# Two more embedding tables as one-hot matmuls, 16-bit ids, dense already transposed, grams in four parts

**Trace summary.** One profiled execution on the slowest core, in us unless ns is written; L12 is line 12 of the kernel. 1 busy time (PEld: TensorE's weight loads), 2 busy tenths in 40 slices (PEclk: granted clock), 3 DMA queues, 4 the chain that ended last, 5 costly groups with the idle time before them and its releaser, 6 DMA issues.

```text
span 119.3 us, 3402 instructions
## 1 busy us (share of the span) xinstructions
PE 96.1 (81%) x1473; PEld 79.2 (66%) x1474; DVE 49.9 (42%) x117; ACT 50.4 (42%) x86; POOL 78.7 (66%) x75
## 2 busy tenths in 40 slices
PE   6909999999507999999982079399969999948993
PEld 2207788888306788888661068398769999847890
DVE  4099679999990039930015000172033303005030
ACT  4046479999924249973105031036121511502212
POOL 3777878898887777986777767777677777000000
PEclk9985599999995589999999657999999999999999
DMA  1799999999999995011211212112122121000000
GB/s 54 227 261 272 246 258 246 228 212 229 229 211 219 260 238 142 25 44 44 69 52 44 66 49 62 54 49 65 51 62 54 49 65 45 22 5 5 0 0 1
DMA packets 7014, 13.46 MB, mean 113 GB/s; under 512 B 2131, under 2 KB 3155, under 8 KB 7000
## 3 DMA queue, kind: packets, MB, share of 16 engines
q1 hardware_dynamic: 4824, 8.80, 31.6%
q0 software_dynamic: 2176, 4.46, 14.2%
HBM read 13.25 MB, written 0.00 MB: 111 GB/s over the span
## 4 chain that ended last, share of the span: by engine, by line
POOL 43%; PE 35%; issue 15%; DMA 4%; ACT 1%
POOL rows L252 43%; PE h_ps L526 9%; PE gram_ps L492 8%; PE bank_ps L539 6%; PE h_ps L519 5%; PE bank_ps L478 4%; DMA rows<-tbl,index 2%; PE bank_ps L548 2%; DMA index<-ids_pt 2%; PE bank_ps L505 1%; PE bank_ps L502 0%; ACT h L305 0%; ACT zt L297 0%; ACT y L311 0%
## 5 line engine op out<-in xcount | busy, mean ns | idle before, releaser
L252 POOL DMA_INDIRECT rows<-tbl,index x68 | 77.9, 1146 | 21.7 <-issue 20.4
L393 DVE TENSOR_SCALAR onehot<-ids_bc,row_id 125x512 fp32r<-125x512 int32 x63 | 26.1, 483 | 13.2 <-PE bank_ps L463 9.7
L459 PE MATMUL bank_ps<-onehot,hi 125*128 125x512 f32 x72 | 22.0, 456 | 3.1 <-ACT hi L268 3.1
L280 ACT ACTIVATE T<-bank_ps 128x512 f32<-128x512 f32 (+1 forms) x20 | 11.2, 568 | 30.4 <-PE bank_ps L478 30.3
L463 PE MATMUL bank_ps<-onehot,lo 125*128 125x512 f32 x72 | 19.8, 422 | 0.0
L459 PEld LDWEIGHTS bank_ps<-onehot,hi 125*128 125x128 f32 x72 | 15.1, 219 | 6.6 <-ACT hi L268 3.6
L478 PE MATMUL bank_ps<-ident,rows 128*128 128x128 f32 x68 | 11.5, 293 | 9.2 <-DMA rows<-tbl,index 9.2
L409 DVE STREAM_TRANSPOSE z<-gram_ps 128x416 f32<-128x416 f32 x4 | 2.5, 618 | 38.3 <-PE gram_ps L492 38.3
L463 PEld LDWEIGHTS bank_ps<-onehot,lo 125*128 125x128 f32 x72 | 15.3, 212 | 3.6
L492 PE MATMUL gram_ps<-T 128*27 128x27 f32 x1024 | 12.8, 197 | 5.6 <-issue 5.0
L492 PEld LDWEIGHTS gram_ps<-T 128*27 128x27 f32 x1024 | 10.9, 108 | 8.0 <-issue 7.3
(11 more groups left out here) (33 smaller groups left out, 49.7 us busy)
## 6 DMA issues: line engine op xcount, KB each, us to landing
raw<-tbl SPq DMA_DIRECT2D x9, 448.0 KB
ids_bc<-ids_small SPq DMA_DIRECT2D x9, 256.0 KB, 8.8
rows<-tbl,index POOLq DMA_INDIRECT x68, 5.3
w1z<-W SPq DMA_DIRECT2D x1, 702.0 KB
w<-W SPq DMA_DIRECT2D x1, 512.0 KB
raw<-tbl SPq DMA_DIRECT2D x9, 52.0 KB
dense_sb<-dense SPq DMA_DIRECT2D x1, 256.0 KB, 8.1
w1d<-W SPq DMA_DIRECT2D x1, 256.0 KB
```

The lines of the kernel that those rows point to most:

```text
L252: nc.gpsimd.indirect_dma_start(out=rows[:, t, s - 1, :], out_offset=None, in_=tables[n], in_offset=bass.IndirectOffsetOnAxis(ap=index[:, t ...
L280: nc.scalar.activation(slot_columns(t, slots), bank_ps[:, r % RING, 0:len(slots) * P].rearrange("d (s b) -> d b s", b=P), ACT.Copy).then_i ...
L393: nc.vector.tensor_scalar(onehot[0:n, j % 2, c, :], ids_bc[0:n, j, :], row_id[0:n, c:c + 1], None, ALU.is_equal).then_inc(onehot_ready, 1)
L459: nc.tensor.matmul(bank_ps[:, r % RING, :], hi[0:n, j % 2, c * D:(c + 1) * D], onehot[0:n, j % 2, c, :], start=(c == 0), stop=False)
```

**Old kernel.**

| what | value |
|---|---|
| time, three runs | 122.41, 121.89, 119.51 us (median 121.89) |
| profiled execution: its own time, its span | 121.12 us, 119.3 us |
| mean granted TensorE clock over the span | 0.914 of full speed |
| busy: PE, PEld, DVE, ACT, POOL | 96.1, 79.2, 49.9, 50.4, 78.7 us |
| one-hot loop on TensorE | 8.8 to 55.8 us |
| DMA share, GB/s, 9.0 to 31.6 us | 1.06, 240 |
| DMA share, GB/s, 47.5 to 55.8 us | 0.12, 37 |
| granted clock, 31.6 to 36.4, 36.4 to 47.5, 47.5 to 55.8 us | 0.91, 0.73, 1.00 |
| TensorE idle for gathered rows behind the loop | 1.63 us before 64.00, 4.35 us before 69.01 |
| last gather issued, last tile's grams begin | 101.2 us, 104.05 us |

**Task.**

```python
e = jnp.stack([tbl_n[ids[:, n]] for n in range(26)], axis=1)   # 512 x 26 x 128, fp32
T = jnp.concatenate([r_dense[:, None, :], e], axis=1)          # 512 x 27 x 128
Z = jnp.einsum('bnd,bmd->bnm', T, T)                           # a 27 x 27 gram for each of 512 rows
z = Z[:, iu0, iu1]                                             # the 351 pairs above the diagonal
h = jnp.concatenate([z, r_dense], axis=1)                      # 512 x 479
h = jnp.maximum(h @ W_top1 + b_top1, 0.0)                      # 479 -> 512
h = jnp.maximum(h @ W_top2 + b_top2, 0.0)                      # 512 -> 256
y = h @ W_top3                                                 # 256 -> 1
```

**Change tried.** Two of the ten tables with 1,250 rows (padded to 1,280, ten chunks of 128) join the nine others (now padded to 1,024, eight chunks of 128), in the middle of the loop; 15 tables are gathered, with 60 indirect DMAs. The ids that are compared come as 16-bit numbers. Dense is transposed by the host, one ScalarE copy puts it into T, and layer one reads it from its own buffer. The tables' sums get four PSUM banks of their own, two tables leaving in one copy; grams and layer one use the same four banks later. The tiles' grams are cut into four parts, and layer one's three parts for the tile before go between them. Twelve warm-up matmuls become 14, and the two in the pair transposes go.

```diff
-SMALL_ROWS = 1024
-MOST_SMALL = 9
-ROWS_PER_PARTITION = 8
+SMALL_ROWS = (1024, 1280)
+MOST_WIDER = 2
-WARM_UP = 12
+WARM_UP = 14
...
+    narrow = [n for n, v in enumerate(table_rows) if padded_rows(v) == SMALL_ROWS[0]]
+    wider = [n for n, v in enumerate(table_rows) if padded_rows(v) == SMALL_ROWS[1]][:MOST_WIDER]
+    half = len(narrow) // 2
+    small = narrow[:half] + wider + narrow[half:]
     large = [n for n in range(len(table_rows)) if n not in small]
-    return large, small, [0] + [n + 1 for n in large] + [n + 1 for n in small]
+    return large, small, [n + 1 for n in large] + [0] + [n + 1 for n in small]
...
-    groups = [range(s, min(s + 4, NL + 1)) for s in range(0, NL + 1, 4)]
+    groups = [range(s, min(s + 4, NL)) for s in range(0, NL, 4)]
...
+    BEHIND_TABLE = {1: 0, 2: 1, 3: 2, 4: 3, 5: 4, 6: 5, 8: 6, 9: 7}
+    IN_GRAM = [8]
+    EARLIER = {1: [9, 10], 2: [12, 13]}
+    LATER = {1: [11], 2: []}
+    NEXT_TO_LAST, LAST = 14, 15
...
-        gram_ps = ctx.enter_context(nc.psum_tensor("gram_ps", [P, 32, 32], F32))
-        h1_ps = ctx.enter_context(nc.psum_tensor("h1_ps", [P, 2, 512], F32))
+        wide_ps = ctx.enter_context(nc.psum_tensor("wide_ps", [P, 4, 512], F32))
+        gram_ps = wide_ps[:, 0:2, :].rearrange("p a (g j) -> p (a g) j", j=32)
+        h1_ps = wide_ps[:, 2:4, :]
...
-        dense_sb = sb("dense_sb", [P, NT, D])
+        dense_sb = sb("dense_sb", [P, B])
...
-        ids_bc = sb("ids_bc", [P, NS, B], I32)
+        ids_bc = sb("ids_bc", [P, NS, B], I16)
...
-            load_ids(0)
+            load_ids(0, 1)
             load_table(0)
-            load_ids(1)
+            load_ids(1, 2)
             load_table(1)
-            sp.dma_start(dense_sb[:], dense.rearrange("(t p) d -> p t d", p=P)).then_inc(dense_in, 16)
-            for j in range(2, NS):
-                load_ids(j)
+            load_ids(2, 3)
+            load_table(2)
+            sp.dma_start(dense_sb[:], dense_t).then_inc(dense_in, 16)
+            load_ids(3, 5)
+            for j in range(RAW, NS):
                 load_table(j)
+                load_ids(min(j + 2, NS), min(j + 3, NS))
...
+            def take_small(k):
+                act.wait_ge(small_ready, min(2 * k + 2, NS))
+                s = DENSE + 1 + 2 * k
+                if 2 * k + 2 <= NS:
+                    nc.scalar.activation(T[:, :, s:s + 2], wide_ps[:, 2 * (k % 2):2 * (k % 2) + 2, :].rearrange("d s b -> d b s"),
+                                         ACT.Copy).then_inc(small_taken, 1)
+                else:
+                    for a, b in ((0, P), (P, B)):
+                        nc.scalar.activation(T[:, a:b, s], wide_ps[:, 2 * (k % 2), a:b], ACT.Copy
+                                             ).then_inc(small_taken, 1)
+            def take_dense():
+                act.wait_ge(dense_in, 16)
+                nc.scalar.activation(T[:, :, DENSE], dense_sb[:], ACT.Copy).then_inc(dense_taken, 1)
...
-                for c in range(RPP - 1):
-                    nc.vector.tensor_scalar(onehot[0:n, j % 2, c, :], ids_bc[0:n, j, :],
-                                            row_id[0:n, c:c + 1], None, ALU.is_equal).then_inc(onehot_ready, 1)
+                    dve.wait_ge(small_ready, j - 1)
+                for c in range(CHUNKS[j] - 1):
+                    nc.vector.tensor_scalar(onehot[:, j % 2, c, :], ids_bc[:, j, :],
+                                            row_id[:, kind(j), c:c + 1], None, ALU.is_equal).then_inc(onehot_ready, 1)
...
-            for t in range(NT):
+            regroup(0)
+            for t in range(1, NT):
+                relu_h1(t - 1)
                 regroup(t)
-                if 1 <= t < NT - 1:
-                    relu_h1(t - 1)
-                if t >= NT - 2:
-                    relu_h1(t)
+            relu_h1(NT - 1)
...
+            def gram(t, part):
+                if part == 0:
+                    pe.wait_ge(bank_taken, fill_of["group", (t + 1) * NG - 1] + 1)
+                    if t == 0:
+                        pe.wait_ge(dense_taken, 1)
+                        pe.wait_ge(small_taken, NP)
+                    else:
+                        pe.wait_ge(small_taken, NP + 1)
+                        pe.wait_ge(z_ready, Z_PARTS * t)
+                for g in range(8 * part, 8 * part + 8):
                     for q in range(4):
                         v = T[:, t * P + 32 * q + g, :]
                         last = nc.tensor.matmul(gram_ps[32 * q:32 * q + F, g, 0:F], v, v, start=True, stop=True)
-                last.then_inc(gram_ready, 1)
+                if part == 3:
+                    last.then_inc(gram_ready, 1)
...
-                if t == 0 and c < 2:
-                    nc.tensor.matmul(bank_ps[:, r % RING, :], warm[:, 0:P], warm[:], start=True, stop=True)
...
-                    nc.tensor.matmul(h1_sums(n), w1d[:, n * P:(n + 1) * P], T[:, t * P:(t + 1) * P, 0],
+                    nc.tensor.matmul(h1_sums(n), w1d[:, n * P:(n + 1) * P], dense_sb[:, t * P:(t + 1) * P],
...
             for j in range(NS):
                 one_hot(j)
-                if 1 <= j <= early:
-                    turn_group(j - 1)
-
+                if j in BEHIND_TABLE:
+                    turn_group(BEHIND_TABLE[j])
+            gram(0, 0)
+            gram(0, 1)
+            for n in IN_GRAM:
+                turn_group(n)
+            gram(0, 2)
+            gram(0, 3)
             layer1_dense(0)
+            for t in (1, 2):
+                gram(t, 0)
+                for c in range(ZC):
+                    turn_pairs(t - 1, c)
+                gram(t, 1)
+                layer1_pairs(t - 1, 0)
+                gram(t, 2)
+                layer1_pairs(t - 1, 1)
+                gram(t, 3)
+                layer1_pairs(t - 1, 2)
+                if t >= 2:
+                    layer3(t - 2)
+                for n in EARLIER[t]:
+                    turn_group(n)
+                for n in range(N2):
+                    layer2(t - 1, n)
+                for n in LATER[t]:
+                    turn_group(n)
+                layer1_dense(t)
+            for c in range(ZC):
+                turn_pairs(2, c)
+            layer3(1)
+            for c in range(ZC):
+                layer1_pairs(2, c)
+            turn_group(NEXT_TO_LAST)
+            for n in range(N2):
+                layer2(2, n)
+            layer1_dense(3)
+            layer3(2)
+            turn_group(LAST)
+            for part in range(4):
+                gram(3, part)
...
```

More of the change, by code:

```diff
@@ L30 @@
 BF16 = mybir.dt.bfloat16
+I16 = mybir.dt.int16
 I32 = mybir.dt.int32
@@ L59, in pair_rows, with dlrm_tower @@
     return rows
-def dlrm_tower(nc, dense, ids_pt, ids_small, tables, W1, b1, W2, b2, W3, out):
-    B, D = dense.shape
+def dlrm_tower(nc, dense_t, ids_pt, ids_small, tables, W1, b1, W2, b2, W3, out):
+    D, B = dense_t.shape
     NT = B // P
@@ L71, in dlrm_tower @@
     NL, NS = len(large), len(small)
-    RPP = ROWS_PER_PARTITION
+    CHUNKS = [tables[n].shape[0] // P for n in small]
+    MOST = max(CHUNKS)
+    DENSE = NL
     F_WIDE = (F + 3) // 4 * 4
@@ L80, in dlrm_tower @@
     assert N1 == 4 and N2 == 2
-    groups = [range(s, min(s + 4, NL + 1)) for s in range(0, NL + 1, 4)]
+    groups = [range(s, min(s + 4, NL)) for s in range(0, NL, 4)]
     NG = len(groups)
[L91 to L104, removed]
-    for t in range(NT):
[L106 to L111, removed]
-        if 1 <= t < NT - 1:
[L113 to L119, removed]
+    NP = (NS + 1) // 2
+    assert NG == 4 and NT == 4 and NS == 11
+    BEHIND_TABLE = {1: 0, 2: 1, 3: 2, 4: 3, 5: 4, 6: 5, 8: 6, 9: 7}
[3 more added lines that the diff above has]
+    NEXT_TO_LAST, LAST = 14, 15
+    fills = [("group", n) for _, n in sorted(BEHIND_TABLE.items())]
+    fills += [("group", n) for n in IN_GRAM]
+    for t in (1, 2):
+        fills += [("pairs", t - 1, c) for c in range(ZC)]
+        if t >= 2:
+            fills += [("y", t - 2)]
+        fills += [("group", n) for n in EARLIER[t]]
+        fills += [("h2", t - 1, n) for n in range(N2)]
+        fills += [("group", n) for n in LATER[t]]
+    fills += [("pairs", 2, c) for c in range(ZC)] + [("y", 1), ("group", NEXT_TO_LAST)]
+    fills += [("h2", 2, n) for n in range(N2)] + [("y", 2), ("group", LAST)]
+    fills += [("pairs", 3, c) for c in range(ZC)] + [("h2", 3, n) for n in range(N2)] + [("y", 3)]
     fill_of = {what: r for r, what in enumerate(fills)}
@@ L192, in dlrm_tower, with kind @@
         block = ctx.enter_context(nc.Block())
-        def table_rows(j):
-            return tables[small[j]].shape[0] // RPP
+        def kind(j):
+            return SMALL_ROWS.index(CHUNKS[j] * P)
         @block.sync
@@ L199, in _, with load_ids @@
             sp.dma_start(index[:], ids_pt).then_inc(index_in, 16)
-            def load_ids(j):
-                sp.dma_start(ids_bc[:, j, :], ids_small[j:j + 1, :].broadcast_to([P, B])).then_inc(ids_in[j], 16)
+            def load_ids(j, k):
```

(129 more changed lines are left out.)

149 lines of the change are left out of this document (62 added, 87 removed).

**Effect.** The kernel now needs 5.3% more time.

The changed kernel takes 127.94 us (median of four runs, 125.66 to 131.35) against 120.94 for the kernel before (119.51 to 122.41): slower, by a ratio of 1.053, 95% interval 1.035 to 1.071. The profiled executions took 121.12 and 128.74 us.

A forecast was written before the change was run, and what follows sets the result against it. No single engine bounds it: TensorE's one-hot tables until 55.8 us, VectorE barely keeping pace, then GpSimd's gathers for the early tiles. 121.9 + 9.4 - 6 - 6 - 4.4 - 2.5 + 2.5 + 2 = 117; predicted 117.0 us, range 112.5 to 122.0.

The forecast's parts named there:

- Most of the stall in the loop goes, -6 us, since the ids bring half the bytes: One-hot loop on TensorE: most of the 4.83 us wait for rows and the slow table behind it go, -6 us.
- one mean for all gathers: GpSimd's gathers, pacing the early tiles after 55.8 us: 68 take 77.9 + 21.7 us, so eight fewer free about 11.
- +9.4 us for two more tables, all on the path: One-hot loop on TensorE: two added tables of ten chunks cost 2 x 10/8 x 3.74 = +9.4 us, all on the path.
- The last regrouping loses the dense product that covered it, +2.5: Tail of the kernel: the last regrouping is no longer covered by the dense product, +2.5 us.
- Dense read from its own buffer: Layer one's dense product: a contiguous operand brings 0.12 us instead of 0.26 for each of 32 products, saving 4.4 us.
- The waits for rows behind the loop: TensorE between 62 and 69 us: two waits for rows (1.6 and 4.35 us) go, -6 us.
- forecast: near 90: GpSimd's gathers: they end near 90 us instead of 101.
- -8.4 behind the loop: Terms behind the loop: waits -6, dense -4.4, fewer groups and warm matmuls -2.5, regrouping +2.5, grams' waits and evictions +2.
- The rival named, a slower comparison of 16-bit ids: VectorE in the loop: comparisons take 0.55 us, bounding it near 66 us; end about 125 us; slower by over 2%: 0.12.

**Why the prediction was wrong.**

The prediction gave 117.0 us (112.5 to 122.0) and 0.66 for faster; the kernel takes 127.94 us against 120.94.

**The main cause.** TensorE asks for gathered rows before they are there. Dense has left the groups of rows that TensorE transposes, so behind the sixth and seventh table of the loop 19 and 23 gathers must have landed instead of 17 and 20. By the trace the 17th and 20th landed at 36.3 and 41.0 us, before TensorE was ready (37.5 and 45.7); the 19th and 23rd landed at 39.9 and 49.3. TensorE waits 7.5 us for rows in the loop instead of 4.83, and the tables behind the two longer waits take 5.0 and 5.3 us instead of 3.74, at a lower clock. So the stall and its slow tables, forecast at -6 us, came to about +3, and the loop grew from 47.0 to 58.6 us, 9.6 of it the two tables' own products.

The rows come that late because GpSimd issues the gathers slowly while VectorE works: the first 23 took 1.77 us each (1.68 in the kernel before), against 1.25 where VectorE rests. With VectorE's comparisons left out behind the first two tables the kernel took 117.8 us, 10.2 less; the same edit took 6.4 from the kernel before, so most of this price is not new, and about 4 us of it are the change's. In the longest wait a slow landing was added: the 23rd gather took 6.5 us, just behind the loads of the weights.

The second cause is the tail: with the last dense product put back behind the last grams the kernel took 124.0 us, 4.0 less. With the groups of rows behind later tables alone it took 123.0, and with both edits, which only change the order of the instructions, 119.1, beside 122.5 for the kernel before on the same chip. With those comparisons left out and the dense product put back it took 113.6, level with the kernel before without those comparisons (113.65).

**"Most of the stall in the loop goes, -6 us, since the ids bring half the bytes" was the step that failed.** The bytes did what was forecast: the DMA share from 16 to 37 us fell from 1.05 to 0.60, and the median time from issue to landing of a gather from 5.3 to 3.1 us. The old stall did go: the 15th gather, which ended it, landed 9.5 us after its issue began in the kernel before and 4.1 us in the changed one, and the wait there fell from 4.83 to 0.78 us. But the forecast did not ask when the gathers that the new order needs next would be issued, and two new waits of 2.51 and 3.64 us stood behind it. A gather takes 0.94 us while VectorE rests and 1.2 to 2.5, at times over 4, while it works. The profile before already showed it (0.94 us from 36.8 to 42.8 us, VectorE idle; 1.2 to 3.6 on either side, VectorE busy), and the forecast took one mean for all gathers.

The Trainium skill has this as a rule: "SBUF — State Buffer", section "Who interferes with whom", says that VectorE and GpSimd share a pair of ports which one instruction at a time holds, that a comparison of this kind can take it when its operands meet the conditions of a two-port mode, and that an instruction with two SBUF inputs takes it against a GpSimd instruction that reads. The trace agrees: a gather that began in a run of comparisons took 1.25 us instead of 0.94, and one that began just after a subtraction ended 0.82 us after it. The section infers that subtractions leave the making of descriptors alone; for these gathers a single subtraction made 1.94 us out of 0.94, and the measurement decides.

**"+9.4 us for two more tables, all on the path" was right as a duration, but not as a price by itself.** A table of ten chunks takes 4.8 us (26.73 to about 31.5). With 36 of the two tables' 40 matmuls left out the kernel still took 128.7 us: the waits for rows grew from 7.5 to 17.7. Two limits stood at about the same height, and removing the one that was counted showed the other. Where the rows come sooner the price shows: with the comparisons left out of both kernels (and the dense product put back), the loop is 9.1 us longer in the changed one, 49.0 against 39.9.

**"The last regrouping loses the dense product that covered it, +2.5" was the right mechanism at too small a size.** The tail from the last grams grew from 15.25 to 17.8 us although 1.5 us of products had left it, so by about 4, as much as putting them back gained. The idle stretch itself is 1.63 us; the forecast left out the granted clock, which stood at 0.56 from 114.25 to 122.07 us, near the lower of TensorE's two levels (1.2 of 2.4 GHz), so that the 24 pair products took 4.97 us instead of 2.94. Over all ten profiles these products take 4.0 to 5.3 us in the five with that idle stretch and 2.8 to 2.9 in four of the five without; the fifth, the kernel before without comparisons, took 3.49, so the stretch is not all that lowers the clock. Another such dip (0.56 from 76.4 to 84.2 us) made two of the first tile's three product groups take 2.08 us instead of 1.16.

**What was right.** Dense read from its own buffer: 8.3 to 4.3 us, forecast -4.4. The waits for rows behind the loop, 1.63 and 4.35 us, went, and the last gather ends at 93.0 us instead of 101.2 (forecast: near 90). Together the forecast gave -8.4 behind the loop; -3.6 was left, with the clock dips and TensorE's idle time between the grams as the losses that the timeline shows.

**The rival named, a slower comparison of 16-bit ids, fell too:** it takes 0.41 us as before. Its time, about 125 us, was nearer the truth, for another reason.

**Open.** How far the later groups help by fewer waits and how far by a better clock isn't settled: in their profile the waits came to 6.9 us, hardly less than 7.5, while the matmuls ran faster. Why the gathers came more slowly there (12 issued by 35 us instead of 17, beside the same work of VectorE) is not known. No run loaded the weights later, so how much of the longest wait is theirs is an estimate. Nor was it tried to make the one-hot chunks in a form that leaves GpSimd free, or on another engine.

**What to carry to other kernels.**

Before counting on rows to come sooner, ask what sets the pace of a gather: its issue, which another engine may hold, or its landing, which a burst of other transfers lengthens; compare single gathers while that engine works and while it rests, not their mean. Work that joins an engine's queue in order must stand where its data is already there, and a place that fitted 20 gathers doesn't fit 23. Keep a real product between the last stage's input and its vector work: the idle stretch costs once, the lower clock behind it again.

**What was not expected of the hardware.**

A single VectorE instruction of 1.23 us delayed the gather that began 0.11 us after it by 1.0 us (1.94 instead of 0.94), while one that began 0.04 us before such an instruction took its 0.94. Behind a subtraction, a run of nine short comparisons, 0.41 us each, stretched a gather to 4.66 us, longer than the whole run of 3.65 us that it met.

In the last tile's grams TensorE stands still for 2.0 to 2.6 us with nothing to wait for, in every kernel run here. The granted clock of what follows isn't settled by that gap: 1.00 over the whole tail in the kernel before and with the dense product put back, 0.89 with that and later groups, 0.56 behind the grams of the changed kernel, where an idle stretch of 1.63 us comes next.
